# A graph network on one core: where the tables for a further pass are made

## The diff under test

The block of its own (`window_tables`) is taken away. Its instructions are now at the end of each sweep's own block, engine by engine, each engine under the same condition on the number of passes. Inside the condition, the four other engines first drain and raise a new semaphore, on which VectorE waits before it begins. The tables use six semaphores of their own, so 6 more are in the range that is cleared at the end of every block. One call of `block_end` per sweep is left instead of two. The arithmetic of the tables is the same.

```diff
@@ semaphores
+        sweep_over, table_ready, table_done, table_across, table_chain, table_stored = (sem(n) for n in (
+            "sweep_over", "table_ready", "table_done", "table_across", "table_chain", "table_stored"))
@@ the tables
-        def window_tables(sweeps, by_edge):
-            def guard(engine):
-                return engine.If(sweeps > 1)
-            with nc.Block() as block:
-                @block.sync
-                def _(sp):
-                    with guard(sp):
-                        sp.wait_ge(scan_done, 1)
...
-                @block.vector
-                def _(dve):
-                    with guard(dve):
-                        link = linker(dve, chain)
...
-                @block.tensor
-                def _(pe):
-                    with guard(pe):
-                        pe.wait_ge(hot_ready, 1)
...
-            block_end()
+        def guard(engine, sweeps):
+            return engine.If(sweeps > 1)
+        def tables_rest(engine, sweeps):
+            with guard(engine, sweeps):
+                engine.drain().then_inc(sweep_over, 1)
+        def tables_sp(sp, sweeps):
+            with guard(sp, sweeps):
+                sp.drain().then_inc(sweep_over, 1)
+                sp.wait_ge(table_done, 1)
...
+        def tables_dve(dve, sweeps, by_edge):
+            with guard(dve, sweeps):
+                dve.wait_ge(sweep_over, 4)
+                link = linker(dve, table_chain)
...
+        def tables_pe(pe, sweeps):
+            with guard(pe, sweeps):
+                pe.drain().then_inc(sweep_over, 1)
+                pe.wait_ge(table_ready, 1)
...
@@ the edge sweep; the sweep of a layer has the same, with its own count
-        def edge_sweep():
+        def edge_sweep(sweeps):
...
                     gather_rows(pool, q_tab, z_done)
+                    tables_rest(pool, sweeps)
...
                     sp.wait_ge(landed, 16 * (1 + 2 * LAYERS))
+                    tables_sp(sp, sweeps)
...
                     run_steps(pe, step, GROUPS, 6, SLOTS)
+                    tables_pe(pe, sweeps)
...
                     run_steps(act, step, GROUPS, 5, SLOTS)
+                    tables_rest(act, sweeps)
...
                     run_steps(dve, step, GROUPS, 7, SLOTS)
+                    tables_dve(dve, sweeps, True)
             block_end()
...
         with nc.Fori(0, sweeps):
-            edge_sweep()
-            window_tables(sweeps, True)
+            edge_sweep(sweeps)
...
             with nc.Fori(0, windows):
-                conv_sweep(layer)
-                window_tables(windows, False)
+                conv_sweep(layer, windows)
```

More of the change, by code:

```diff
@@ new lines, in guard @@
+        def guard(engine, sweeps):
[7 more added lines that the diff above has]
+                sp.wait_ge(table_done, 1)
+                with nc.allow_non_contiguous_dma("rows of 256 bytes"):
+                    sp.dma_start(rel_tab.rearrange("(a q) e -> q a e", q=P), rel_bf).then_inc(table_stored, 16)
+                sp.wait_ge(table_stored, 16)
+                stand(sp)
@@ new lines, in tables_dve @@
+        def tables_dve(dve, sweeps, by_edge):
+            with guard(dve, sweeps):
+                dve.wait_ge(sweep_over, 4)
+                link = linker(dve, table_chain)
+                step = 1.0 if by_edge else facts[:, 1:2]
+                link(nc.vector.tensor_scalar(shift[:, 2:3], shift[:, 2:3], step, None, ALU.add))
+                link(nc.vector.tensor_tensor(shift[:, 3:4], shift[:, 2:3], facts[:, 1:2], ALU.is_ge))
+                link(nc.vector.tensor_tensor(shift[:, 1:2], shift[:, 1:2], shift[:, 3:4], ALU.add))
+                link(nc.vector.tensor_tensor(shift[:, 3:4], shift[:, 3:4], facts[:, 1:2], ALU.mult))
+                link(nc.vector.tensor_tensor(shift[:, 2:3], shift[:, 2:3], shift[:, 3:4], ALU.subtract))
+                link(nc.vector.tensor_tensor(shift[:, 3:4], shift[:, 1:2], facts[:, 0:1], ALU.is_lt))
+                link(nc.vector.tensor_tensor(shift[:, 1:2], shift[:, 1:2], shift[:, 3:4], ALU.mult))
+                link(nc.vector.tensor_scalar(shift[:, 0:1], shift[:, 1:2], float(WINDOW), None, ALU.mult))
+                link(nc.vector.tensor_scalar(base_f[:, :], lo[:, :], shift[:, 0:1], None, ALU.add))
+                link(nc.vector.tensor_scalar(base_f[:, :], base_f[:, :], float(N), None, ALU.min))
+                nc.vector.tensor_tensor(rel, dst_f[:, :, :], base_f[:, :, None].to_broadcast([P, BLOCKS, P]),
+                                        ALU.subtract).then_inc(table_ready, 1)
+                dve.wait_ge(table_ready, 1)
+                nc.vector.tensor_scalar(rel_bf, rel, -1.0, float(WINDOW), ALU.max, ALU.min).then_inc(table_done, 1)
+                link(nc.vector.tensor_scalar(picks[:, 0:1], facts[:, 2:3], -1.0, 1.0, ALU.mult, ALU.add))
+                link(nc.vector.tensor_tensor(picks[:, 1:2], iota_p[:, :], shift[:, 2:3], ALU.is_equal))
+                link(nc.vector.tensor_tensor(picks[:, 2:3], picks[:, 1:2], facts[:, 2:3], ALU.mult))
+                link(nc.vector.tensor_scalar(lastw, last_c[:, :], picks[:, 0:1], picks[:, 2:3], ALU.mult, ALU.add))
+                dve.wait_ge(table_across, 1)
+                for a in range(0, BLOCKS, GROUP):
+                    b = min(a + GROUP, BLOCKS)
+                    link(nc.vector.tensor_copy(rel_c[:, a * P:b * P], banks[a // GROUP][:, 0:(b - a) * P]))
+                    nc.vector.tensor_copy(base_i[:, a * P:b * P], banks[2 + a // GROUP][0:1, 0:(b - a) * P])
+                    each = slice(a * P // GROUP, b * P // GROUP)
+                    link(nc.vector.scalar_tensor_tensor(
+                        out=pace[:, each], in0=banks[2 + a // GROUP][0:1, 0:(b - a) * P]
+                        .rearrange("a (g t) -> a g t", t=GROUP)[:, :, 0],
+                        scalar=in_order[:, 0:1], in1=even_base[:, each], op0=ALU.mult, op1=ALU.add))
+                    nc.vector.tensor_scalar(node_base[:, each], pace[:, each], float(TOP_BASE), None, ALU.min)
+                link(nc.vector.scalar_tensor_tensor(out=work, in0=rel_c, scalar=1.0, in1=lastw,
+                                                    op0=ALU.add, op1=ALU.mult))
+                nc.vector.tensor_scalar(keys[:, :, 0], work, -1.0, None, ALU.add)
+                nc.vector.tensor_copy(keys[:, :, 1], rel_c)
+                link(nc.vector.tensor_scalar(inside, rel_c, 0.0, None, ALU.is_ge))
+                link(nc.vector.scalar_tensor_tensor(out=inside, in0=rel_c, scalar=WINDOW - 1.0, in1=inside,
+                                                    op0=ALU.is_le, op1=ALU.mult))
+                link(nc.vector.scalar_tensor_tensor(out=work, in0=type_c, scalar=float(WINDOW), in1=rel_c,
+                                                    op0=ALU.mult, op1=ALU.add))
+                link(nc.vector.scalar_tensor_tensor(out=work, in0=work, scalar=1.0, in1=inside,
+                                                    op0=ALU.add, op1=ALU.mult))
+                nc.vector.tensor_scalar(key_rn[:, :], work, -1.0, None, ALU.add)
@@ new lines, in tables_pe @@
+        def tables_pe(pe, sweeps):
+            with guard(pe, sweeps):
+                pe.drain().then_inc(sweep_over, 1)
+                pe.wait_ge(table_ready, 1)
+                for a in range(BLOCKS):
+                    nc.tensor.transpose(banks[a // GROUP][:, (a % GROUP) * P:(a % GROUP + 1) * P], rel[:, a, :],
+                                        ident[:, :])
+                    last = nc.tensor.transpose(banks[2 + a // GROUP][0:1, (a % GROUP) * P:(a % GROUP + 1) * P],
+                                               base_f[:, a:a + 1], ident[:, :])
+                last.then_inc(table_across, 1)
@@ L1209, in far_tile, with conv_sweep @@
             return at, (s - k) // SPELL + (1 if k >= FAR_START else 0)
-        def conv_sweep(layer):
+        def conv_sweep(layer, windows):
             first, final = layer == 0, layer == LAYERS - 1
@@ L1256, in _ @@
                     gather_rows(pool, table, z_done, not first)
+                    tables_rest(pool, windows)
                 @block.sync
@@ L1302, in _ @@
                         sp.wait_ge(rows_stored[q], 16 * ((PAIRS + 1 - q) // 2))
+                    tables_sp(sp, windows)
                 def side_here(engine, s, k):
@@ L1377, in _ @@
                     run_steps(pe, step, GROUPS, 9, *((SLOTS, LEAD) if first else (SPELL, 1, 1)))
+                    tables_pe(pe, windows)
                 @block.scalar
@@ L1434, in _ @@
                     run_steps(act, step, GROUPS, 10, *((SLOTS, LEAD) if first else (SPELL, 1, 1)))
+                    tables_rest(act, windows)
                 @block.vector
@@ L1539, in _ @@
                     run_steps(dve, step, GROUPS, 11 if final else 7, SLOTS, LEAD)
+                    tables_dve(dve, windows, False)
             block_end()
```

## The program it belongs to

```python
def _layernorm(x, axis=-1, eps=1e-05): ...

def mish(x): return x * jnp.tanh(jax.nn.softplus(x))

# N = 6250 nodes, E = 106250 edges sorted by dst, D = 128, R = 8 relations
# step 1: edge convolution with a maximum over each node's edges
x_i, x_j = x[dst], x[src]
feat = jnp.concatenate([x_i, x_j - x_i], axis=-1)
m = mish(feat @ W1 + b1) @ W2 + b2
agg = jax.ops.segment_max(m, dst, num_segments=6250)
y = batch_norm(agg) * gamma + beta
x = _layernorm(x + y)

# step 2: three relational convolutions with a shared residual
def rgcn_conv(x, src, dst, etype, W, root, bias):
    xw = jnp.einsum('nd,rdo->rno', x, W)
    counts = segment_sum(ones, etype * n + dst, r * n)
    msg = xw[etype, src] / jnp.maximum(counts[etype * n + dst], 1.0)
    return segment_sum(msg, dst, n) + x @ root + bias
res = x @ res_w + res_b
h = x
for W, root, b in layers:           # 3 layers
    h = res + relu(rgcn_conv(h, src, dst, edge_type, W, root, b))
out = _layernorm(x + h)
```

## The kernel as it stood

| what | before |
|---|---|
| median of 3 runs (lowest to highest) | 4363.73 us (4360.44 to 4364.42) |
| the profiled execution's own time | 4363.48 us |
| span of the profiled execution | 4361.8 us |
| PE busy | 3232.1 us (74%) |
| PEld busy | 2668.8 us (61%) |
| DVE busy | 2685.5 us (62%) |
| ACT busy | 1498.3 us (34%) |
| POOL busy | 3186.4 us (73%) |
| granted TensorE clock, mean | 0.78 |

### One profiled run, no edit

How to read it: one execution, slowest core, us unless ns; L and a number is a source line. 1 busy time by engine, 2 the same in 40 slices (tenths; PEclk the granted TensorE clock), 3 DMA queues, 4 the chain that set the end, 5 groups by cost and what they waited for, 6 DMA issues and landing times. The chain is left out here.

```text
span 4361.8 us, 103931 instructions
## 1 busy us (share of the span) xinstructions
PE 3232.1 (74%) x18290; PEld 2668.8 (61%) x18290; DVE 2685.5 (62%) x10870; ACT 1498.3 (34%) x4322; POOL 3186.4 (73%) x3374
## 2 busy tenths in 40 slices
PE   5888888888667777777766777777776777777666
PEld 4656566566456666666655666666665666666665
DVE  4888888888766666666644444444444555555555
ACT  4767666666522222222221211212121222222221
POOL 5777777777377777777767777777776777777775
PEclk7888877888777888877878777778776777777786
DMA  6333333333222222222222222222222222222222
GB/s 171 98 98 97 96 97 99 97 97 96 60 67 70 70 69 70 69 70 68 70 58 66 67 67 67 67 68 66 68 67 58 73 75 72 75 72 75 74 73 62
DMA packets 372991, 337.77 MB, mean 77 GB/s; under 512 B 168547, under 2 KB 305737, under 8 KB 372810
## 3 DMA queue, kind: packets, MB, share of 16 engines
q0 software_dynamic: 105600, 216.24, 19.2%
q1 hardware_dynamic: 262760, 118.37, 10.5%
q10 hardware_dynamic: 4450, 1.48, 0.1%
HBM read 303.22 MB, written 32.45 MB: 77 GB/s over the span
## 5 line engine op out<-in xcount | busy, mean ns | idle before, releaser
L776 POOL DMA_INDIRECT rows<-h_tab,idx_stage x2469 | 2342.4, 949 | 802.9 <-issue 674.7
L1330 PE MATMUL bank<-arena,rows 128*128 128x128 f32 x4992 | 1105.8, 337 | 854.2 <-DMA rows<-h_tab,idx_stage 787.3
L1330 PEld LDWEIGHTS bank<-arena,rows 128*128 128x128 f32 x4992 | 801.0, 219 | 1113.1 <-DMA rows<-h_tab,idx_stage 956.8
L1352 PE MATMUL bank<-arena,w_all 128*128 128x128 f32 x4992 | 1000.2, 384 | 2.5 <-ACT arena L1399 2.5
L776 POOL DMA_INDIRECT rows<-q_tab,idx_stage x831 | 799.1, 962 | 259.3 <-issue 233.1
L805 ACT CAST idx_stage<-src_c 128x4 int32 (+1 forms) x832 | 158.9, 191 | 2343.1 <-PE bank L1330 1867.5
L1352 PEld LDWEIGHTS bank<-arena,w_all 128*128 128x128 f32 x4992 | 959.5, 295 | 6.3 <-ACT arena L1399 3.1
L1504 DVE TENSOR_TENSOR acc<-acc,bank 128x16 f32 x2496 | 429.9, 172 | 623.8 <-PE bank L1352 346.2
L1485 DVE TENSOR_SCALAR arena<-iota_row,arena 128x128 f32<-128x128 f32 x1664 | 483.7, 368 | 15.2
L1399 ACT COPY arena<-bank 128x512 f32<-128x512 f32 x624 | 361.4, 579 | 0.0
L918 PE MATMUL bank<-arena,w2m 128*128 128x512 f32 x416 | 315.7, 851 | 3.4 <-DVE arena L989 3.3
(11 more groups left out here) (204 smaller groups left out, 3844.9 us busy)
## 6 DMA issues: line engine op xcount, KB each, us to landing
rows<-h_tab,idx_stage POOLq DMA_INDIRECT x2469
arena<-reset_tab SPq DMA_DIRECT2D x104, 256.0 KB
arena<-h_tab SPq DMA_DIRECT2D x416, 64.0 KB
arena<-h_tab SPq DMA_DIRECT2D x1536, 0.5 KB
arena<-h_tab ACTq DMA_DIRECT2D x1536, 0.5 KB
h_tab<-arena SPq DMA_DIRECT2D x209, 64.0 KB, 2.1
p_ring<-p_tab SPq DMA_DIRECT2D x832, 12.0 KB
arena<-fac_tab SPq DMA_DIRECT2D x832, 0.8 KB
```

Of the source, the lines that this page charges most:

```text
L776: pool.indirect_dma_start(rows[0:n, t, :], None, table, bass.IndirectOffsetOnAxis(ap=idx_stage[0:n, t:t + 1], axis=0)).then_inc(row_landed ...
L1330: last = nc.tensor.matmul(banks[c][:, t * P:(t + 1) * P], rows[:, slot * GROUP + t, :], onehot[:, c, t, :], start=(t == 0), stop=True, ski ...
L1352: last = nc.tensor.matmul(banks[4 + q][:, 0:2 * GROUP * WINDOW].rearrange("p (t n) -> p t n", n=WINDOW), w_here[:, r * P:(r + 1) * P], z_s ...
```

## Forecast, written ahead of the run

Gathers and TensorE set the pace within sweeps; the change acts only between them. Four boundaries at 1.5 us take 6 us off 4363.7 us, giving 4358 us, range 4351 to 4365.

## On the chip

The edit hardly moved the run time (-0.16%).

| what | before | after |
|---|---|---|
| median (lowest to highest) | 4361.5 us (4358.27 to 4370.19) | 4355.66 us (4349.36 to 4359.98) |
| span of the profiled execution | 4361.8 us | 4353.8 us |
| VectorE busy | 2685.5 us | 2689.6 us |
| GpSimd busy | 3186.4 us | 3184.2 us |
| granted TensorE clock, mean of the profiled execution | 0.780 | 0.787 |

With 20 runs of each kernel the medians differ by 5.8 us. The ratio by the runs is 0.9984 (7.0 us) with a 95% interval of 0.9978 to 0.999, which is 4.4 to 9.6 us. The predicted time was 4358 us. The spans differ by 8.0 us, more than the medians: the profiled execution of the kernel before took 4363.48 us, which is 2 us over its median.

The account below looks back on a forecast made before the run.

Parts of the forecast that it names:

- a second round at each of four boundaries: Between sweeps: the skipped table block still costs entering and leaving, reset, clear and barrier, all on the path; 6 us.
- The price: One round at a boundary, from comparing SyncE gaps with two rounds and with one: 1.3 to 1.6 us.
- The bound of about 1.8 us for one round: Behind the edge sweep: two rounds lie in VectorE's 3.53 us to its next instruction, bounding one at about 1.8 us.
- the conditional branch: Branch over the skipped table bodies: only moved by the change, so nothing was counted for it.
- What should give back: At the boundaries: six more cleared semaphores and the guard ahead of the block's exit may cost a few tenths each.
- The other side: Skipped bodies and loop count in sweep programs delay branches or steps: 2 to 3 us a boundary, near 4368 us; slower 0.08.

## Looking back

### Why the prediction was right, and where a step was off

**Cause.** A round here means: all engines enter and leave a block, GpSimd resets and clears the semaphores, and all engines meet at a barrier. The prediction said that the table block, skipped at run time, still costs a second round at each of four boundaries, with nothing else running. This is shown. With only the instructions and conditions of the tables taken out of their block, and the empty rounds kept, the kernel took 4360.96 us, against 4361.71 us for the kernel before in the same series. With the round removed, as the change does, it took 4355.66 us. The main cause of the 5.8 us between the medians is that one round per boundary is gone, four in all: the trace has 10 clears of the semaphores before and 6 after. TensorE's mean granted clock was 0.780 before and 0.787 after, but outside the boundaries the two profiled executions differ by only 0.75 us, so the gain doesn't come from there.

**Size.** The prediction priced a round at 1.3 to 1.6 us, by comparing boundaries with two rounds and with one round, took 1.5, and summed 6 us. The price was low. The gap on SyncE, from the issue of its last store to its first load of the next layer, fell by 1.73 us behind layer 0 (5.25 to 3.52) and 1.75 behind layer 1 (5.23 to 3.48), VectorE's idle time behind the edge sweep by 1.70 (3.53 to 1.83), and the time from the last VectorE instruction to the end of the span by 2.07 (5.98 to 3.91): 7.25 us. The comparison took the boundaries behind the preparation (3.93 us) and behind the normalisations (3.64 us) as what one round leaves behind a layer, and a layer with one round leaves 3.48 to 3.52 us. The bound of about 1.8 us for one round, half of the 3.53 us behind the edge sweep, held for that boundary and the two behind it, and not for the end of the kernel.

The forecast of 4358 us started from 4363.7 us, a median of three runs. From the 4361.5 us of 20 runs the same 6 us lead to 4355.5 us, and 4355.66 was measured. That the two are this close is luck: the interval of the difference is 4.4 to 9.6 us, so the medians can't tell 6 us from 7.25, and the gaps of the traces say 7.25.

**The end of the kernel.** Here the fall was 2.07 us, some 0.3 us more than elsewhere. SyncE's waits at the line of the barrier (us in total, times, longest) show where this lies. Behind layer 0 of the kernel before:

```profile
SPq L260 <- PEq L260: 2.3, 2, 1.1
```

and at its end:

```profile
SPq L260 <- PEq L260: 2.7, 2, 1.6
```

One of the two barriers at the end held SyncE 1.6 us. The kernel with empty rounds has the same 2.7 us there, and the one barrier left after the change takes 1.2 us. So about 0.4 us of the 2.07 is a slower second round at that place; why it was slower is open.

**What a round consists of.** Calls of the reset, clear and barrier, added four at a time behind each sweep, lengthened the gaps by 1.24 us each at two boundaries and by 1.34 and 1.22 us at the others. Of the 1.24 us, the clear of the semaphores takes 0.72 us on GpSimd and the reset 0.23 us, which leaves 0.3 us for the barrier and what lies between. Added empty blocks lengthened the gaps by 0.33 us each. The Trainium skill, Runtime: NRT & Kernel Launch, section "The ~15µs preamble/postamble breakdown", puts the pass of the runtime's own barrier over five engines at about 355 ns. No run here shows that barrier; the empty block, which also makes the engines meet, came out at 0.33 us by the gaps.

**The branch.** The prediction counted nothing for the conditional branch, since it is only moved. That step was wrong, and it is where part of the missing size lies. Taking the conditions and bodies out of the separate block shortened the boundaries by 0.19 us (edge sweep), 0.26 and 0.25 us (layers 0 and 1) and 0.16 us (end). Taking them out at their new place, at the end of the sweep's block, shortened the first two by 0.05 and 0.02 us. Behind layer 1 the gap grew instead, by 0.43 us, of which SyncE's longer wait for its last store to land is 0.4 us, and at the end it shrank by 0.15 us. So moving them saved 0.14 to 0.25 us at each of the three inner boundaries and nothing that can be seen at the end. The longest of the branches is TensorE's, with 208 ns. In the separate block it came when no engine had other work. At the new place TensorE reaches it 4.5 us before VectorE reaches its own at the edge sweep, and in the last layer 6.4 us before SyncE is through with its last store.

**What should give back.** The prediction allowed a few tenths at each boundary for six more semaphores in the cleared range and for the guard. It is less. The clear of the semaphores took 677 ns before and 719 ns after (medians), so the six cost 0.04 us a round. At the boundary ahead of layer 0, where only the range grew, VectorE's idle time went from 5.69 to 5.75 us. The guard costs the 0.02 to 0.05 us above at two boundaries, and at most 0.15 us at the end.

**The other side.** The way to a slower kernel was that the skipped bodies inside the sweep's program, or the loop count kept over the inner loops, would delay branches or steps, by 2 to 3 us a boundary, to about 4368 us. No row stood behind the 2 to 3 us. It didn't happen: the changed kernel without the tables took 4354.93 us, within 0.8 us of the one with them. The edge sweep itself took 1074.3 us before and 1072.3 us with the skipped bodies at its end. With no bodies anywhere and the sweep as before it took 1072.2 us, and with the bodies and added empty blocks 1074.7 us. So the 2 us between them go with the execution and not with the bodies.

**What stays open.** Why one barrier at the end of the kernel took 0.4 us longer, and why one store behind layer 1 landed 0.4 us later, wasn't tested. Nor was the reason why the medians rose by more than the gaps when rounds were added.

### What to carry to other kernels

The block whose body was skipped was not free. Look for the idle time of all engines between two blocks, and ask how many rounds of block, clear and barrier lie in it. Here one round was 1.7 to 2.1 us (0.72 us of it the clear of the semaphores), all of it on the path, and putting conditional work at the end of the block before it took the round away. The gain is that price times the number of boundaries, so by this estimate it counts where sweeps are short or many; with four boundaries in 4361 us it was 0.16%.

### What the runs showed of the hardware that was not expected

The parts of a round added up in the gaps: 1.24 us for the reset, clear and barrier, 0.33 us for an empty block, and 0.16 to 0.26 us for conditions and jumps, against 1.70 to 1.75 us removed. The largest single part is the clear of the semaphores, 677 ns, and 719 ns when the range held six more.

The branch over a skipped body took 208 ns on TensorE, 45 ns on SyncE and about 70 ns on VectorE. The conditions cost 0.16 to 0.26 us in a block where nothing else is done and 0.02 to 0.05 us at the end of a working one at the two boundaries where nothing else differed.

Added rounds cost more by the medians (1.45 and 0.48 us) than by the inner gaps (1.24 and 0.33 us). In the profiled executions the rest of the span, outside the four boundaries, varied too: with VectorE's idle time at the three inner boundaries and the time behind its last instruction taken off, it is 4338.6 us before, 4338.1 us after, 4337.5 us with the bodies taken out and the rounds kept, 4337.3 us with the tables taken out of the changed kernel, 4340.1 us with the added calls of reset, clear and barrier, and 4342.7 us with the added empty blocks. So a gap read from the trace was the sharper measure of a cost of one or two microseconds.
